# Low parts on GpSimd, the first normalising on DVE alone, query rows moved by ScalarE, maxima turned in one pass

## The edit

1. The low parts of the gated values of the first half of the tokens (11 tiles) are formed by GpSimd, those of the second half still by DVE. 2. DVE normalises all four early tiles; before, GpSimd did tiles 1 and 3. 3. For the first queries ScalarE issues the four DMAs of the high parts right after the copy that makes them, and the first copy (`qevict` 0) stands ahead of the low parts of the keys (`klo`) in the list; the sync engine issues only the two DMAs of the low parts. 4. The maxima are turned with two matmuls a unit instead of four, and moved by four DMAs instead of two.

```diff
 Q_DMAS = 6
-M_DMAS = 2
+M_DMAS = 4
 U_DMAS = 6
...
 PER_SLOT = 13
+LOW_ON_POOL = range(HT)
 MAX_AT, MROW_AT, PV_AT, TURN_AT, EXP_AT = (0, 3, 5), 11, 9, 9, (9, 11, 12)
...
     return slice(piece * n, (piece + 1) * n)
+def low_on_pool(half, k):
+    return half * HT + k in LOW_ON_POOL
...
              ("bn", 4), ("bn", 5), ("bn", 6), ("bn", 7), ("stats", 2), ("ln", 2),
-             ("kcopy", 0), ("klo", 0), ("ulo", 0), ("spread", 0), ("qevict", 0), ("qevict", 1), ("qmove", 0)]
+             ("kcopy", 0), ("qevict", 0), ("klo", 0), ("ulo", 0), ("spread", 0), ("qmove", 0), ("qevict", 1)]
     for i in (0, 1, 2, 3):
...
     loads = raw_loads(steps)
+    pool_no = number([s for s in steps if s[0] == "gsplit" and low_on_pool(*s[1:])], {"gsplit"})
+    dve_no = number([s for s in steps if s[0] == "gsplit" and not low_on_pool(*s[1:])], {"gsplit"})
     raw_list = [entry for entries in loads.values() for entry in entries]
...
         rowmax = sb("rowmax", [P, 2, 2, 4])
-        msplit = sb("msplit", [P, 16 + P], F32R)
-        mrow = sb("mrow", [16, SEQ])
+        msplit = sb("msplit", [P, P], F32R)
+        mrow = sb("mrow", [32, P])
         p0 = sb("p0", [P, 2, 2, 2, SEQ])
...
         std_ready = sem("std_ready")
-        rstd_ready = sem("rstd_ready")
         xn_ready = sem("xn_ready")
-        xn_odd = sem("xn_odd")
         xhi_ready = sem("xhi_ready")
...
         g_lo = sem("g_lo")
+        g_lo_pool = sem("g_lo_pool")
         o_hi = sem("o_hi")
...
             return qsplit[:, o // 2, o % 2, :]
+        def q_rows(k, e, blk):
+            r0 = e * UPPER + blk * HDIM
+            return stack[k % 2][r0:r0 + HDIM, :, :].bitcast(F32)
+        def q_source(k, e, part):
+            return qsplit[e * UPPER:(e + 1) * UPPER, k % 2, part, :].bitcast(F32)
...
                 for blk, part in ((0, 0), (2, 0), (1, 1)):
+                    if k == 0 and part == 0:
+                        continue
                     if part == 1:
...
                     for e in range(2):
-                        r0 = e * UPPER + blk * HDIM
-                        sp.dma_start(stack[k % 2][r0:r0 + HDIM, :, :].bitcast(F32),
-                                     qsplit[e * UPPER:(e + 1) * UPPER, k % 2, part, :].bitcast(F32)
-                                     ).then_inc(q_moved[k % 2], 16)
+                        sp.dma_start(q_rows(k, e, blk), q_source(k, e, part)).then_inc(q_moved[k % 2], 16)
...
                 sp.wait_ge(mrow_ready, u + 1)
-                for e in range(2):
-                    r0 = e * UPPER + QK_ROWS
-                    sp.dma_start(stack[(u // 2) % 2][r0:r0 + 2, :, b2 * SEQ:(b2 + 1) * SEQ].bitcast(F32),
-                                 mrow[8 * e:8 * e + 8, :]).then_inc(m_moved, 16)
+                for qt in (1, 0):
+                    t0 = b2 * SEQ + qt * P
+                    for e in range(2):
+                        r0 = e * UPPER + QK_ROWS
+                        m0 = 8 * (2 * qt + e)
+                        sp.dma_start(stack[(u // 2) % 2][r0:r0 + 2, :, t0:t0 + P].bitcast(F32),
+                                     mrow[m0:m0 + 8, :]).then_inc(m_moved, 16)
...
                 ps = take_bank(step)
-                if i >= EARLY_TILES:
-                    pe.wait_ge(xn_ready, i + 1 - EARLY_TILES // 2)
-                elif i % 2 == 1:
-                    pe.wait_ge(xn_odd, i // 2 + 1)
-                else:
-                    pe.wait_ge(xn_ready, i // 2 + 1)
+                pe.wait_ge(xn_ready, i + 1)
                 for c in range(DT):
...
                 pe.wait_ge(m_ready, u + 1)
-                for qt in range(2):
-                    for e, rows in enumerate(ROWS):
-                        mm = pe.matmul(aux(step, e)[:, qt * UPPER:(qt + 1) * UPPER], msplit[rows, 16 * qt:16 * qt + P],
-                                       ident_r[rows, :], start=True, stop=True)
+                for e, rows in enumerate(ROWS):
+                    mm = pe.matmul(aux(step, e)[:, 0:UPPER], msplit[rows, :], ident_r[rows, :], start=True, stop=True)
                 mm.then_inc(aux_filled, 1)
...
                         pe.wait_ge(f_read, 2 * pair + 2)
-                pe.wait_ge(g_lo, half * HT + k + 1)
+                if low_on_pool(half, k):
+                    pe.wait_ge(g_lo_pool, pool_no["gsplit", half, k] + 1)
+                else:
+                    pe.wait_ge(g_lo, dve_no["gsplit", half, k] + 1)
                 if half == 0:
...
                     nc.scalar.copy(qsplit[:, k % 2, 0, :], aux(step)).then_inc(q_hi, 1)
+                elif kind == "qmove" and step[1] == 0:
+                    act.wait_ge(q_hi, 1)
+                    for blk in (0, 2):
+                        for e in range(2):
+                            act.dma_start(q_rows(0, e, blk), q_source(0, e, 0)).then_inc(q_moved[0], 16)
                 elif kind == "ffn1":
...
                         act.wait_ge(m_moved, 16 * M_DMAS * u)
-                    nc.scalar.copy(mrow[:].rearrange("r (a b q) -> r b a q", a=2, b=2),
-                                   aux_both(step)[0:16, :, 0:P].rearrange("r b (a q) -> r b a q", a=2)
-                                   ).then_inc(mrow_ready, 1)
+                    nc.scalar.copy(mrow[:].rearrange("r (b q) -> r b q", b=2),
+                                   aux_both(step)[0:32, :, 0:UPPER]).then_inc(mrow_ready, 1)
                 elif kind == "exp":
...
                 link(nc.vector.tensor_tensor(t, t, var, ALU.mult))
-                nc.vector.scalar_tensor_tensor(out=lnv[:, 3, cols], in0=t, scalar=1.5, in1=root,
-                                               op0=ALU.add, op1=ALU.mult).then_inc(rstd_ready, 1)
-                dve.wait_ge(rstd_ready, h + 1)
+                link(nc.vector.scalar_tensor_tensor(out=lnv[:, 3, cols], in0=t, scalar=1.5, in1=root,
+                                                    op0=ALU.add, op1=ALU.mult))
                 for i in range(*LN_GROUPS[h]):
-                    if i % 2 == 0 or i >= EARLY_TILES:
-                        nc.vector.tensor_scalar(xn_tile(i), x_tile(i), mv[:, i, 0:1], lnv[:, 3, i:i + 1],
-                                                ALU.subtract, ALU.mult).then_inc(xn_ready, 1)
+                    nc.vector.tensor_scalar(xn_tile(i), x_tile(i), mv[:, i, 0:1], lnv[:, 3, i:i + 1],
+                                            ALU.subtract, ALU.mult).then_inc(xn_ready, 1)
...
                     _, half, k = step
+                    if low_on_pool(half, k):
+                        continue
                     dve.wait_ge(g_hi, half * HT + k + 1)
...
                         subtract_rows(lora2_t[rows, c0:c1], split_src(step)[rows, 0:c1 - c0])
-                elif kind == "ln" and step[1] < EARLY_TILES // 2:
-                    i = 2 * step[1] + 1
-                    pool.wait_ge(rstd_ready, step[1] + 1)
-                    nc.gpsimd.tensor_scalar(xn_tile(i), x_tile(i), mv[:, i, 0:1], lnv[:, 3, i:i + 1],
-                                            ALU.subtract, ALU.mult).then_inc(xn_odd, 1)
                 elif kind == "w":
...
                     masked[0] += 1
+                elif kind == "gsplit":
+                    _, half, k = step
+                    if not low_on_pool(half, k):
+                        continue
+                    pool.wait_ge(g_hi, half * HT + k + 1)
+                    nc.gpsimd.tensor_tensor(g_entry(half, k, 1), g_src(half, k),
+                                            g_entry(half, k, 0).bitcast(F32), ALU.subtract).then_inc(g_lo_pool, 1)
                 elif kind == "osplit":
```

## The computation

```python
xn = _layernorm(x, axis=-1)
# attention
q = (x @ wq).reshape(B, T, N_HEADS, HEAD_DIM); k = x @ wk; v = x @ wv
scores = jnp.einsum('bqhd,bkd->bhqk', q, k) * scale
probs = jax.nn.softmax(jnp.where(causal[None, None], scores, -jnp.inf), axis=-1)
s = jnp.einsum('bhqk,bkd->bqhd', probs, v).reshape(B, T, C) @ wo
# feed-forward; every _lora_linear(x, w, a, b) is x @ w.T + 2 * (x @ a.T) @ b.T
h1 = _lora_linear(x, w1, lora_A1, lora_B1)
h3 = _lora_linear(x, w3, lora_A3, lora_B3)
g = _silu(_lora_linear(jax.nn.silu(h1) * h3, w2, lora_A2, lora_B2))
return x0 + s * g        # in s and h1, h3 the x is xn; x0 is the input
```

## Baseline

| | |
|---|---|
| time, median of 3 (lowest to highest) | 332.94 us (331.31 to 335.27) |
| the profiled execution: its time, its span | 330.45 us, 328.7 us |
| TensorE matmuls | 312.4 us busy, 95% |
| DVE | 222.2 us, 68% |
| ScalarE | 127.0 us, 39% |
| GpSimd | 125.8 us, 38% |
| L1136, low parts of the gated values, DVE, x22 | 19.9 us, mean 913 ns |
| L1187, low parts of the weights, GpSimd, 128x512, x22 | 28.6 us, mean 1305 ns |
| L1003, normalising of one tile, DVE | 0.55 us |
| L1210, normalising of one tile, GpSimd, x2 | 4.7 us, mean 2342 ns |

### Profiler output for the unedited kernel

One profiled execution on the slowest core, in us unless ns is written; L12 is line 12 of the kernel. 1 busy time (PEld: TensorE's weight loads), 2 busy tenths in 40 slices (PEclk: granted clock), 3 DMA queues, 4 the chain that ended last, 5 costly groups with the idle time before them and its releaser, 6 DMA issues.

```text
span 328.7 us, 6998 instructions
## 1 busy us (share of the span) xinstructions
PE 312.4 (95%) x2615; PEld 244.2 (74%) x2615; DVE 222.2 (68%) x777; ACT 127.0 (39%) x201; POOL 125.8 (38%) x118
## 2 busy tenths in 40 slices
PE   6899799999999999999999999988997989999996
PEld 2786587978787786878778686857776756787885
DVE  6796568654786967478687558898896853381554
ACT  3455423416235241532525063454626274562000
POOL 2853642405134140514257074634534022595000
PEclk9999999999999999999999999997999999999999
DMA  7935691203601610172171119308211000120352
GB/s 219 301 118 106 101 191 64 68 1 58 108 31 39 131 36 0 52 107 65 41 119 44 45 36 160 107 28 159 69 68 34 0 4 2 39 91 0 102 188 96
DMA packets 15528, 26.52 MB, mean 81 GB/s; under 512 B 2260, under 2 KB 3380, under 8 KB 15496
## 3 DMA queue, kind: packets, MB, share of 16 engines
q1 hardware_dynamic: 15496, 26.08, 33.0%
HBM read 16.83 MB, written 2.10 MB: 58 GB/s over the span
## 4 chain that ended last, share of the span: by engine, by line
PE 80%; DVE 9%; DMA 2%; SPq 2%; issue 2%; POOL 1%; ACT 1%; DVEq 0%
PE bank L694 33%; PE bank L802 18%; PE bank_pair L773 5%; PE bank_pair L577 4%; PE bank_pair L578 4%; PE bank_pair L579 4%; PE bank_pair L722 3%; PE bank_pair L760 3%; PE bank_pair L777 2%; PE bank_pair L729 2%; PE bank_pair L757 2%; DMA stack<-qsplit 2%; POOL g L1210 1%; PE bank L703 1%; DVE bank_pair L1102 1%
## 5 line engine op out<-in xcount | busy, mean ns | idle before, releaser
L694 PE MATMUL bank<-xsplit,w 64*128 64x512 f32 x1056 | 138.4, 392 | 0.8 <-DVE g L1086 0.8
L694 PEld LDWEIGHTS bank<-xsplit,w 64*128 64x128 f32 x1056 | 101.4, 185 | 15.4 <-issue 1.7
L1102 DVE CUSTOM_DVE_ANT_0 bank_pair<-bank_pair,mask 128x256 f32<-128x256 f32 (+1 forms) x256 | 82.8, 392 | 28.1 <-PE bank_pair L722 27.0
L1226 POOL TENSOR_SCALAR_AFFINE_SELECT p<-p 128x512 f32<-128x512 f32 (+1 forms) x48 | 38.4, 805 | 111.8 <-ACT p L938 111.6
L938 ACT ACTIVATE p<-bank_pair 128x1024 f32<-128x1024 f32 x48 | 48.4, 1025 | 51.8 <-PE bank_pair L757 51.2
L802 PE MATMUL bank<-w,xsplit 64*128 64x512 f32 x336 | 41.7, 390 | 0.3 <-PE bank L802 0.3
L802 PEld LDWEIGHTS bank<-w,xsplit 64*128 64x128 f32 x336 | 32.7, 184 | 6.1 <-issue 1.5
L1102 DVE DVE_READ_ACCUMULATOR2_ANT rowmax<- 128x1 f32 x256 | 36.1, 141 | 0.0
L1187 POOL TENSOR_TENSOR w<-raw,w 128x512 fp32r<-128x512 f32 x22 | 28.6, 1305 | 17.4 <-ACT w L855 17.2
L919 ACT ACTIVATE u_t<-bank 128x512 f32<-128x512 f32 x22 | 13.2, 599 | 48.0 <-PE bank L703 47.9
L802 PE MATMUL bank<-w,wq_s 64*128 64x512 f32 x192 | 26.3, 408 | 1.0 <-DVE g L1143 1.0
(11 more groups left out here) (118 smaller groups left out, 415.9 us busy)
## 6 DMA issues: line engine op xcount, KB each, us to landing
stack<-qsplit SPq DMA_DIRECT2D x48, 128.0 KB, 4.6
raw<-in_w13T SPq DMA_DIRECT2D x22, 256.0 KB, 3.0
raw<-in_w2T SPq DMA_DIRECT2D x11, 256.0 KB, 2.7
g<-in_x SPq DMA_DIRECT2D x8, 256.0 KB, 5.4
raw<-in_xT SPq DMA_DIRECT2D x8, 256.0 KB, 2.8
outT<-p SPq DMA_DIRECT2D x7, 256.0 KB, 2.0
raw<-in_wq SPq DMA_DIRECT2D x4, 256.0 KB, 5.0
raw<-in_wo SPq DMA_DIRECT2D x4, 256.0 KB, 2.7
```

The source lines that it names most:

```text
L694: mm = pe.matmul(bank[2 * half + w][:, :], w13[rows, t % 2, w, w_part, c * P:(c + 1) * P], x_parts(c, half)[m_part][rows], start=not strai ...
L1102: last = nc.vector.tensor_tensor_reduce(out=scores, in0=scores, in1=m, scale=1.0, scalar=-3.0e38, op0=ALU.add, op1=ALU.max, accum_out=out)
L1226: nc.gpsimd.affine_select(out=v, in_=v, compare_op=ALU.is_ge, fill=0.0, base=0, pattern=[[0, nh], [1, P]], channel_multiplier=-1).then_inc ...
```

## Expected

TensorE, busy 95% of the span, was taken to bound the kernel. The terms 0.8 + 2 + 2.7 + 2.2 + 0.6 = 8.3 us took 332.94 to 324.6 us, range 320.8 to 329.0.

## On the chip

Change in run time: -1.1%.

Before 332.12 us (median of four, 331.09 to 335.27), after 328.23 us (327.6 to 329.34): ratio 0.9885, 95% interval 0.9837 to 0.9933. The change saves 3.9 us; 8.3 were forecast. Executions of one kernel differ by up to four microseconds, and the mean granted clock differs with them: of the changed kernel's four executions, 327.60 and 327.73 us had 0.999 of full clock, 328.72 and 329.34 us 0.995.

A forecast was written before the change was run, and what follows sets the result against it.

The forecast's parts named there:

- the first stage: Start of the kernel: normalising all early tiles on DVE, 0.8 us, and issuing queries' rows from ScalarE, 2 us.
- the clock that the waits cost: Down projection: after the first merged-weight wait the clock falls to 0.86 for 8 us; 0.6 of 1.1 us lost counted.
- the first two terms: Low parts off DVE's queue with the clock, 2.2 + 0.6 us, and the maxima's fewer weight loads, 2.7 us.
- Low parts ahead of the merged weights in DVE's queue: Down projection: DVE's low parts explain most of TensorE's waits of 1.43 and 1.77 us; 2.2 us counted.
- the feared queue of eleven waits (339 us): Rival: GpSimd's low parts queue behind masks and weight splits, 14 us of new TensorE waits; chance of slower 0.03.
- Two weight loads fewer in every unit: Turning of the maxima: two loads instead of four save half of 0.34 us, 0.17 us a unit, 2.7 us for 16.
- All early tiles on DVE at 0.55 us each: Start: TensorE's 1.02 us wait for GpSimd's tile goes, DVE reaches x's low parts one tile later; 0.8 us gained.
- Queries' rows from ScalarE, 2 of the 2.35 us: Before the first scores: four of six row copies issued from ScalarE, less queued before the last two; 2 us gained.

## Looking back

### Why the prediction was half right

The forecast was 324.6 us, with a range up to 329.0. The measured 328.23 us lies inside the range; of the 8.3 us of forecast gain 3.9 came. The main cause of the gain is the low parts of the gated values going from DVE to GpSimd. With them alone put back on DVE the kernel took 331.92 us, as long as the unchanged one beside it (331.77), against 328.23 with the whole change: 3.7 us. The main cause of what is missing is the first stage, which was to give 2.8 us and cost 1.0. By medians of the kernels with one part put back, the sum is:

| part | forecast | measured |
|---|---|---|
| low parts on GpSimd, with the clock that the waits cost | 2.2 + 0.6 us | 331.92 - 328.23 = 3.7 us |
| maxima turned with two matmuls | 2.7 us | 330.19 - 328.23 = 2.0 us |
| first stage: normalising and queries' move | 0.8 + 2 us | 327.24 - 328.23 = -1.0 us |
| sum | 8.3 us | 4.7 us; the whole change measured 3.9 us |

The intervals of the ratios are 0.2 to 0.5% to each side, so a part is known to about one microsecond. The first stage's miss, 3.8 us of the 4.4 lacking, stands out of that. That the first two terms together come out nearly as forecast (5.7 us for 5.5) is in part luck: one was too small by about as much as the other was too large.

- **Low parts ahead of the merged weights in DVE's queue.** Right in place and mechanism: TensorE waited 1.43 and 1.77 us for the merged weights before, 0.92 and 0.84 after, and 1.53 and 1.89 with the low parts alone put back on DVE. Between the scores of attention units 12 and 15, which hold both waits, the traces give 45.71 us before, 45.51 with the low parts put back, and 42.43 after. The split of the 2.8 us was off: the two waits shrank by 1.44 us, where 2.2 were counted, and the clock gave more than the 0.6 counted. From 216 to 232 us the granted clock averaged 0.93 and then 0.86 before, by an estimate from these some 1.7 us lost, and was full after. That a shorter wait keeps the clock up is not shown, though: with the maxima's turning put back this wait was short too, 0.85 us, and the clock still averaged 0.79 from 224 to 232 us in the trace. GpSimd made each low part in 1.3 us with no wait of TensorE, so the feared queue of eleven waits (339 us) did not come.

- **Two weight loads fewer in every unit.** Right in mechanism, the size too large: halving the 0.34 us took the loads as evenly spaced and the rest of the gap as theirs. Two loads and the step to the next take 0.24 us, so the trace shows 0.10 us a unit and not 0.17, or 1.6 us for the 16 units. With the maxima's turning alone put back the kernel took 330.19 us, 2.0 more; its traced execution also had the fall of the clock just named.

- **All early tiles on DVE at 0.55 us each.** Here the step failed: "with all four tiles on DVE at 0.55 us the first wait goes". The wait, 1.02 us before, became 1.60 us. The duration was taken from a stretch in which GpSimd's low parts were not being formed. Relieved of its two tiles of 2.34 us, GpSimd began the low parts of wq at 10.77 us instead of 13.38, in the very stretch in which DVE ends the second statistics. DVE's 128x2 multiply then took 1.26 us instead of 0.16 and the two tiles 1.90 us instead of some 1.1; TensorE waited 1.60 us, and in the profiled execution its clock fell to the lower level afterwards. The multiply took 1.26 or 1.27 us in all four kernels in whose traces GpSimd's split began there, and 0.16 us in the four others. With GpSimd's splits held back until the tiles were normalised, and nothing else different, the kernel took 325.36 us, 2.9 us less than the changed one. The Trainium skill ("SBUF — State Buffer", section "Who interferes with whom") says that DVE and GpSimd share a pair of SBUF ports, that a DVE instruction with two SBUF inputs, or in a two-port mode, which a tensor_scalar can enter, contends for it with GpSimd's reads, and that the one which issues first keeps it for the whole instruction. The trace agrees: the multiply began 0.04 us after GpSimd's split and ended at 12.07 us, about when the first of the two splits did (10.77 us and half of 2.50). DVE's low parts of x, with one of their two inputs in PSUM, kept 0.63 us each (2.53 us for four) beside the same splits in the kernel with the splits held.

- **Queries' rows from ScalarE, 2 of the 2.35 us.** This step failed too. The wait went, and the time did not: TensorE waited 1.21 and 0.80 us for the low-rank rows instead, and 0.57 us of idle time stayed, 2.58 us in all. The first of the two waits is from crowding: beside ScalarE's copies the six copies of the first low-rank rows landed in 2.8 to 4.5 us (median 3.6) instead of 2.0. The second is not: the next six, issued some 12 us later, landed in a median of 2.1 us (at most 2.8), about as before. But they were issued from 0.96 us after TensorE's first scores on, before from 0.80 us ahead of them: TensorE, no longer held up at the queries' rows, had got ahead of the copies, and the old wait had covered this one. With the queries' move alone put back the kernel took 328.02 us, with the whole change 328.23. With the old normalising the new move cost 329.1 - 327.24 = 1.9 us by medians; in the traces TensorE then waited 3.1 us for the low-rank rows, against 2.2 for the queries, and those two executions differ by only 0.4 us. The prediction looked at one destination of the queue only. The Trainium skill ("DMA: Bandwidth & Descriptors", section "Queues, rings and completion order") says that the sync engine's and ScalarE's queues are rings on the same 16 engines, served in turn packet by packet. The landing times of the first six copies agree: a second queue moved the queries' copies forward at the others' cost.

The trace before held a warning of the collision, in a place where TensorE stayed busy: DVE's operation on 128x4 numbers took 0.65 us beside GpSimd's split of the weights and ended with it, at 19.01 and 18.99 us. It took 0.17 us in the kernel with GpSimd's splits held, where no split ran beside it.

```profile
17.70 1.29 POOL L1187 TENSOR_TENSOR w<-raw,w 128x512 fp32r<-128x512 f32 x1 [0.53 <-ACT w L855]
...
18.36 0.65 DVE L985 TENSOR_SCALAR lnv<-mv 128x4 f32<-128x4 f32 x1
```

What stays open is how much of the 1.9 us is the transfers' crowding, how much is ScalarE's order (issuing the four copies also kept its second query copy back, in the changed kernel's trace from 24.55 to 27.50 us), and how much is the clock, whose mean was lower in the slower executions with the old normalising and the new move (0.990 to 0.995 against 0.998). No run separates them.

### What to carry to other kernels

Work taken from an engine lets its next work start earlier; look what that runs beside, and whether the two share a port, before a duration from a quiet stretch is put into a sum. When a wait for one transfer is shortened by issuing it earlier, list the transfers that now come behind it and who waits for them. An engine that isn't the bottleneck (GpSimd, 38% busy before and 41% after) can bring a gain by taking work off another's queue, if what then comes sooner in that queue is what the bottleneck waits for.

### What the runs showed of the hardware

- A DVE operation on 128x2 numbers that began 0.04 us after a GpSimd subtraction of 128x512 took 1.26 us, 0.16 us without one: it paid the whole of the other engine's instruction. One on 128x4 numbers that began in the middle of such a subtraction took 0.83 us and ended with it (17.70 to 18.53 us, the subtraction 17.22 to 18.51, in the kernel with GpSimd's splits held).
- A wait can cost more than itself, but need not. With the queries' move put back TensorE waited 2.31 us, and in 36 to 40 us the granted clock then averaged 0.57: unit 0's second scores came 3.86 us after the first (36.33 to 40.19 us). In the kernel before, the same wait of 2.35 us was followed by full clock, and they came 2.37 us after (36.64 to 39.01); with GpSimd's splits held, without that wait, 2.38 us after (34.73 to 37.11).
- Two DMA queues in use at once slowed the small copies: the six `ust` copies of 32 KB that the sync engine issued beside ScalarE's 512 KB landed in up to 4.5 us; in the kernel before and the two with the queries' move put back, which issued nothing on ScalarE's queue, all `ust` copies landed in at most 2.0 us.
